# Byte offsets instead of row numbers in the tables that a routed expert layer is loaded by

## The chip, the cores and the metric

The kernel runs on one core of a Trainium2 chip. The metric is the device time of one execution in microseconds (us). The core's engines are TensorE (PE), VectorE (DVE), ScalarE (ACT), GpSimd (POOL) and SyncE (SP). SP computes nothing here: it waits on semaphores, reads numbers into its registers and issues transfers (DMAs).

## The reference

64 images of 96 by 96 are cut into 36 patches each, embedded in 128 features, and joined by a class token: 2368 tokens. One attention layer with eight heads follows, and then a two-level mixture of experts, the part that this change touches:

```python
logits1 = xt @ g1                                   # 8 groups
v1, i1 = jax.lax.top_k(logits1, 2)
logits2 = jnp.einsum('td,gde->tge', xt, g2)         # 8 experts in each group
v2, i2 = jax.lax.top_k(logits2, 2)
h = jax.nn.relu(jnp.einsum('td,gedh->tgeh', xt, W1) + b1)   # d = 128, hidden 256
y = jnp.einsum('tgeh,gehd->tged', h, W2) + b2
out = jnp.einsum('tgd,tg->td', jnp.einsum('tged,tge->tgd', y, c2), c1)
```

c1 and c2 are softmax weights that are zero for all but the picked groups and experts, so a token needs 2 x 2 = 4 of the 64 experts.

## The kernel before

Each engine has its own program; they meet at semaphores only. The program has three stages: embedding and attention, routing, and the experts with the final sum.

**Routing.** The 2368 tokens are 19 tiles of 128 rows, taken in three batches (tiles 0 to 4, 5 to 11, 12 to 18). DVE finds each token's four experts and its place in each expert's list (`route`). The DRAM tensor `x_dram` holds a region of CAP = 2432 rows for every expert, a row being 130 float32 numbers (520 bytes): the normed token, its index and its weight. POOL scatters the rows of each batch to their places with one indirect DMA for each tile and pick (line 550, 76 in all, semaphore `dispatched`).

**Filling.** An expert's list is processed in halves of 64 rows, so the last half must be padded. SP writes one block of 64 padding rows behind each of the 64 lists (`fill_rows`, line 324). The first row of each block comes from the table `fill_base` (64 int32 numbers in SBUF), which DVE writes in line 1061. Then SP issues the last four pieces of the expert weights `w` (line 383 by way of 399), and waits for `tiles_known`, `filled` and `dispatched` (lines 402 to 406).

**Experts.** There are 106 tiles of two halves, each half with an expert of its own. For tile j SP loads two blocks of 64 rows into slot j % 12 of the ring `xg` (line 417, 212 loads). Before it loads into a slot for the second time it waits until the result of the tile 12 earlier has been scattered (line 411). The first rows of the blocks stand in the table `tile_base`, which DVE writes in line 1097. The helper `numbers` (line 314) moves eight table entries at a time to SP's registers, once for every four tiles. PE then transposes the tile (line 863), multiplies with the two experts' W1 (line 870) and W2 (line 882); DVE copies the two experts' weights to a fixed place (line 1134), copies the transposed tile (line 1138) and does one of the four relus (line 1142); ACT does the other three (line 682) and weights the result (line 692); POOL scatters it to `y_dram` (line 559). In the end SP loads `y_dram` back (line 427), DVE and POOL add four picks to each token, and SP stores the result (line 434).

The order on SP is that of its program text: 64 fills, four weight loads, the waits, 212 block loads with 27 table reads among them, and then the final loads and stores. Nothing on SP overtakes anything else on SP.

Of the kernel before, what the change touches and what calls it, by code (L numbers as in the profile page):

```python
# [20 lines left out]
P = 128  # L21
# [20 lines left out]
EXPERTS = NG * NE  # L42
# [4 lines left out]
HALF = P // 2  # L47
# [7 lines left out]
CAP = TILES * P  # L55
FILL = EXPERTS * CAP
PICKED = T * PICKS
NOWHERE = 1 << 30
ROW = D + 2
GOT = 6  # L60
AT_ONCE = 8
SPLITS = 3
QUAD = 4
WIDE = 64
# [20 lines left out]
ALU = mybir.AluOpType  # L85
# [2 lines left out]
F32 = mybir.dt.float32  # L88
BF16 = mybir.dt.bfloat16
I32 = mybir.dt.int32  # L90
ds = bass.ds


def build(nc, patches, small, w_dram, b2_dram, out):
# [3 lines left out]
    with ExitStack() as ctx:  # L98
        def sb(name, shape, dt=F32):
            return ctx.enter_context(nc.sbuf_tensor(name, shape, dt))  # L100

        def sem(name):
            return ctx.enter_context(nc.semaphore(name))

        bank = [ctx.enter_context(nc.psum_tensor(f"bank{i}", [P, 512], F32)) for i in range(8)]


        bias_dram = nc.dram_tensor("bias_dram", [IMAGES, SPLITS, HEADS, TOK], BF16, kind="Internal").ap()
        x_dram = nc.dram_tensor("x_dram", [FILL + HALF, ROW], F32, kind="Internal").ap()
        y_dram = nc.dram_tensor("y_dram", [PICKED, D], F32, kind="Internal").ap()  # L110

        w = sb("w", [P, EXPERTS * W_COLS])
        b2 = sb("b2", [EXPERTS, D])
# [12 lines left out]
        expert_no = sb("expert_no", [P, EXPERTS])  # L128
        fill = sb("fill", [HALF, ROW])
# [8 lines left out]
        def at(shape, dt=F32):  # L138

            n = 1  # L140
            for s in shape[1:]:
                n *= s
            words = n if dt in (F32, I32) else -(-n // 2)
            a = arena[0:shape[0], used[0]:used[0] + words]
            used[0] += words
            assert used[0] <= arena_words, used[0]
            if dt != F32:
                a = a.bitcast(dt)
            if len(shape) > 2:
                names = "abcdef"[:len(shape) - 1]  # L150
                a = a.rearrange("p (" + " ".join(names) + ") -> p " + " ".join(names),
                                **{k: s for k, s in zip(names, shape[1:])})
            return a
# [5 lines left out]

        bias_words = SPLITS * GT  # L160
        x_sb = w[:, bias_words:bias_words + K_CHUNKS * GP * GROUPS_OF_IMAGES].rearrange("p (g c n) -> p g c n", c=K_CHUNKS, n=GP)
# [6 lines left out]
        cb_m = at([HEADS, GT])  # L168
        bias_parts = w[0:HEADS, 0:bias_words].bitcast(BF16).rearrange("p (r s t) -> p r s t", r=2, s=SPLITS)

# [23 lines left out]
        share = at([P, 2, 2, TILES * 2])  # L194
        pos_i = at([P, TILES, PICKS], I32)
        tile_expert = at([1, 2 * P], I32)
        tile_base = at([1, 2 * P], I32)
        fill_base = at([1, EXPERTS], I32)
        used_c = used[0]
# [27 lines left out]
        place = at([P, 2, LARGEST, PICKS])  # L227
        count_i = at([P, EXPERTS], I32)
        count_s = at([P, EXPERTS], I32)
        tiles_f = at([P, EXPERTS])  # L230
        tiles_end = at([P, EXPERTS])
        cmp = at([P, 2, EXPERTS])
# [3 lines left out]
        xg = at([P, RING, ROW])  # L236
# [31 lines left out]
        x_got = [sem(f"x_got{r}") for r in range(RING)]  # L268
# [43 lines left out]
        def numbers(eng, table, first, n, largest):  # L312

            _, v = nc.values_load_multi_w_load_instructions(  # L314
                table[0:1, first:first + n], engines=(eng.engine,), min_val=0, max_val=largest,
                skip_runtime_bounds_check_because="VectorE bounds what it writes to the table")
            return v

        def fill_rows(eng):

            for e in range(EXPERTS):
                if e % AT_ONCE == 0:
                    first = numbers(eng, fill_base, e, AT_ONCE, FILL - HALF)
                eng.dma_start(x_dram[ds(first[e % AT_ONCE], HALF)], fill[:, :]).then_inc(S["filled"], 16)  # L324

        def scatters_to(r):
            return -(-(EXPERT_TILES - r) // RING)
# [11 lines left out]
        def _(sp):  # L339
# [14 lines left out]
            def store_bias(g):  # L354
                sp.wait_ge(S["bias_split"], g + 1)
                for k in range(SPLITS):
                    sp.dma_start(bias_dram[g * GROUP:(g + 1) * GROUP, k].rearrange("b h t -> h b t"),
# [3 lines left out]
            def load_bias(q):  # L361
                sp.wait_ge(bias_stored[q % 2], (q // 2 + 1) * 16 * SPLITS)
                sp.dma_start(bias_row[0:2 * SPLITS, q % 2],
                             bias_dram[q * GROUP:(q + 1) * GROUP].rearrange("(q a) s h t -> (a s) q (h t)", a=2)
                             ).then_inc(bias_loaded[q % 2], 16)
# [26 lines left out]

            sp.wait_ge(S["counts_known"], 1)
            fill_rows(sp)


# [10 lines left out]
            for j in range(EXPERT_TILES):  # L407
                slot = j % RING
                if j >= RING:

                    sp.wait_ge(y_scattered[slot], j // RING * 16)
                if j % (AT_ONCE // 2) == 0:
                    n = min(AT_ONCE, (EXPERT_TILES - j) * 2)
                    first = numbers(sp, tile_base, j * 2, n, FILL)
                for x in range(2):
                    row = first[j % (AT_ONCE // 2) * 2 + x]
                    sp.dma_start(xg[x * HALF:(x + 1) * HALF, slot], x_dram[ds(row, HALF)]).then_inc(x_got[slot], 16)  # L417


            for r in range(RING):  # L420
# [10 lines left out]
            for i in range(TILES):  # L431
                n = P if i < TILES - 1 else LAST
# [459 lines left out]
        def _(dve):  # L892
            v = nc.vector
# [83 lines left out]
            def link(ins):  # L977
                n_r[0] += 1
                ins.then_inc(S["route"], 1)
                dve.wait_ge(S["route"], n_r[0])  # L980
# [18 lines left out]
            def route(b, i0, i1):  # L999
                n = i1 - i0  # L1000
# [40 lines left out]
                for k in range(2):  # L1041
                    last = v.scalar_tensor_tensor(out=pl[0][:, :, :, k], in0=lg, scalar=float(NE * CAP), in1=pl[0][:, :, :, k],
                                                  op0=ALU.mult, op1=ALU.add)
# [14 lines left out]

                if i1 == TILES:
                    dve.wait_ge(S["totals_mm"], 1)  # L1060
                    v.scalar_tensor_tensor(out=fill_base, in0=expert_no[0:1, :], scalar=float(CAP), in1=bank[5][0:1, 0:EXPERTS],
                                           op0=ALU.mult, op1=ALU.add).then_inc(S["counts_known"], 1)
                dve.wait_ge(S["rank_mm"], b + 1)
                rank = bank[6][:, 0:n * EXPERTS].rearrange("p (i g e) -> p i g e", g=NG, e=NE)
                for a in range(2):
# [9 lines left out]
            for b, (i0, i1) in enumerate(batches):  # L1075
                rows(b, i0, i1)
                route(b, i0, i1)
# [7 lines left out]
            for c in range(2):  # L1085
# [7 lines left out]
                                        op0=ALU.mult, op1=ALU.add))  # L1093
            v.tensor_scalar(tile_col[:, 2:4], tile_col[:, 2:4], float(FILL), None, ALU.min).then_inc(S["columns_ready"], 1)
            dve.wait_ge(S["columns_mm"], 1)
            v.tensor_scalar(tile_expert, bank[7][0:1, 0:2 * P], float(EXPERTS - 1), None, ALU.min)
            v.tensor_copy(tile_base, bank[7][0:1, 2 * P:4 * P]).then_inc(S["tiles_known"], 1)
            dve.wait_ge(S["tiles_known"], 1)

            sh2 = [share[:, 1, b, :].rearrange("p (i a) -> p i a", a=2).unsqueeze(3) for b in range(2)]  # L1100
# [50 lines left out]
            for i in range(TILES + 1):  # L1151
                if i < TILES:
                    n = P if i < TILES - 1 else LAST
# [5 lines left out]
                if i >= 1:  # L1159
                    k = i - 1  # L1160
                    n = P if k < TILES - 1 else LAST
# [35 lines left out]
```

## Time and profile before

| what | us |
|---|---|
| median of three runs | 498.54 (497.09 to 498.62) |
| the profiled execution | 498.19 |
| span of its trace, first to last instruction | 496.4 |
| busy in the span: PE, DVE, POOL, ACT | 330.6, 307.3, 262.3, 208.0 |
| SP issues the 64 fills | 237.6 to 284.1 |
| SP issues the 212 block loads | 287.0 to 454.9 |
| PE's first and last transposed expert tile start | 292.6 and 457.8 |

The times of the lower rows are counted from the start of the span. An engine named with a q (SPq) is its sequencer: register work and the issue of transfers, which are not counted as busy time. In a chain of waits each piece is followed back to what released it; "issue" is time in which the profile shows nothing to wait for. L324 is line 324 of the kernel before.

### The profile page before, as it was taken

What the parts mean: (1) busy time and instruction counts of PE and PEld (TensorE: products, weight loads), DVE (VectorE), ACT (ScalarE), POOL (GpSimd) and SP (SyncE); (2) the same over time, 40 slices, a digit from 0 to 9 for tenths busy, and PEclk for the clock granted to TensorE, in tenths of its full rate; (3) what the DMA queues carried; (4) which work ended last, traced back from release to release, by engine and by line L of the source; (5) the groups of instructions that cost most, each with busy time, mean ns of one, the idle gap of its engine ahead of it and who ended that gap; (6) DMA issues with size and microseconds to landing.
All of it is one profiled execution on the core that took longest, in us unless ns stands there. A gap on an engine that the chain in (4) does not pass through costs nothing.

```text
span 496.4 us, 12549 instructions
## 1 busy us (share of the span) xinstructions
PE 330.6 (67%) x4129; PEld 232.8 (47%) x4129; DVE 307.3 (62%) x925; ACT 208.0 (42%) x758; POOL 262.3 (53%) x306
## 2 busy tenths in 40 slices
PE   3999789999985051261147639988978788798100
PEld 2666367777763031030024327666656666576000
DVE  0344456666654987969751128877877787887262
ACT  1344355555544052250013216765656566665100
POOL 5075774444400047477777506756566566667341
PEclk9999999999985555555555559999999999999655
DMA  8800019666500001011333352333332222321491
GB/s 332 299 6 4 3 44 363 207 207 217 171 1 0 0 29 50 31 49 54 86 99 98 79 206 61 81 83 85 83 82 78 70 80 76 84 66 36 133 301 56
DMA packets 41483, 50.74 MB, mean 102 GB/s; under 512 B 10797, under 2 KB 31186, under 8 KB 41424
## 3 DMA queue, kind: packets, MB, share of 16 engines
q1 hardware_dynamic: 35600, 40.19, 26.4%
q0 software_dynamic: 5824, 9.80, 6.0%
q8 instruction: 32, 0.52, 0.5%
q14 instruction: 27, 0.22, 0.1%
HBM read 36.67 MB, written 15.36 MB: 105 GB/s over the span
## 4 chain that ended last, share of the span: by engine, by line
SPq 37%; PE 28%; DVE 12%; issue 9%; DMA 4%; ACT 4%; POOL 3%; POOLq 0%; DVEq 0%; ACTq 0%
SPq L417 25%; SPq L324 7%; PE bank L712 5%; SPq L314 4%; DMA arena<-y_dram 3%; PE bank L760 3%; PE bank L812 3%; PE bank L768 3%; PE bank L782 3%; PE bank L796 3%; PE bank L790 3%; PE bank L774 1%; DVE arena L1010 1%; ACT arena L649 1%; DVE arena L1017 1%
## 5 line engine op out<-in xcount | busy, mean ns | idle before, releaser
L559 POOL DMA_INDIRECT y_dram<-arena x106 | 106.0, 1000 | 76.3 <-ACT arena L692 46.3
L682 ACT ACTIVATE arena<-bank,arena 128x64 f32<-128x64 f32 x318 | 76.5, 311 | 73.7 <-PE bank L870 73.4
L1134 DVE COPY arena<-w 128x514 f32 x212 | 87.2, 454 | 30.0 <-PE bank L882 17.4
L870 PE MATMUL bank<-arena 128*64 128x64 f32 x1696 | 73.9, 231 | 1.3 <-DVE arena L1138 1.2
L550 POOL DMA_INDIRECT x_dram<-arena x48 | 46.7, 973 | 42.7 <-DVE arena L1071 28.4
L870 PEld LDWEIGHTS bank<-arena 128*64 128x64 f32 x1696 | 59.2, 140 | 14.6 <-DVE arena L1138 2.1
L882 PE MATMUL bank<-arena 128*64 128x128 f32 x848 | 65.6, 276 | 0.2 <-ACT arena L682 0.2
L513 POOL TENSOR_TENSOR arena<-arena,wp 128x592 f32<-128x592 f32 x32 | 38.1, 1193 | 35.6 <-PE bank L774 35.5
L863 PE MATMUL bank<-ident,arena 128*128 128x128 f32 x106 | 35.2, 334 | 31.6 <-DMA arena<-x_dram 31.4
L882 PEld LDWEIGHTS bank<-arena 128*64 128x64 f32 x848 | 45.4, 139 | 0.5 <-ACT arena L682 0.5
L692 ACT ACTIVATE arena<-bank,arena 128x128 f32<-128x128 f32 x106 | 39.9, 376 | 0.9 <-PE bank L882 0.5
L863 PEld LDWEIGHTS bank<-ident,arena 128*128 128x128 f32 x106 | 14.9, 141 | 52.0 <-DMA arena<-x_dram 32.2
L550 POOL DMA_INDIRECT x_dram<-w,arena x28 | 27.7, 990 | 13.6 <-issue 7.9
L908 DVE RECIPROCAL arena<-arena 128x296 f32<-128x296 f32 x8 | 16.0, 2004 | 30.0 <-ACT arena L591 30.0
L1142 DVE TENSOR_SCALAR arena<-bank,arena 128x64 f32<-128x64 f32 x106 | 29.2, 276 | 8.3 <-PE bank L870 8.3
L1138 DVE COPY arena<-bank 128x128 f32<-128x128 f32 x106 | 29.9, 282 | 7.1 <-PE bank L863 6.8
L712 PE MATMUL bank<-w,wp 128*128 128x288 f32 (+1 forms) x96 | 27.1, 436 | 8.4 <-DVE hT L896 8.4
L828 PE MATMUL bank<-arena,ones_b 128*128 128x448 bf16 (+1 forms) x3 | 2.4, 784 | 39.9 <-DVE arena L1031 39.9
L928 DVE TENSOR_REDUCE arena<-bank 128x8 f32<-128x296 f32 x32 | 14.9, 467 | 22.5 <-PE bank L774 22.5
L712 PEld LDWEIGHTS bank<-w,wp 128*128 128x128 f32 x96 | 19.7, 206 | 14.2 <-DVE hT L896 8.3
L760 PE MATMUL bank<-arena 128*64 128x296 f32 x128 | 22.4, 428 | 2.3 <-DVE bank L920 1.6
L612 ACT ACTIVATE ctxT<-bank 128x74 f32<-128x74 f32 x32 | 7.5, 234 | 36.1 <-PE bank L778 36.1
(171 smaller groups left out, 592.0 us busy)
## 6 DMA issues: line engine op xcount, KB each, us to landing
w<-w_in SPq DMA_DIRECT2D x32, 514.0 KB, 3.5
w<-patches_in SPq DMA_DIRECT2D x8, 864.0 KB, 5.4
arena<-x_dram SPq DMA_DIRECT2D x212, 32.5 KB
arena<-y_dram SPq DMA_DIRECT2D x18, 256.0 KB, 4.0
x_dram<-fill SPq DMA_DIRECT2D x65, 32.5 KB, 5.2
y_dram<-arena POOLq DMA_INDIRECT x106, 2.6
out<-arena SPq DMA_DIRECT2D x18, 64.0 KB, 3.5
x_dram<-arena POOLq DMA_INDIRECT x48, 2.4
```

The source lines that it names most:

```text
L417: sp.dma_start(xg[x * HALF:(x + 1) * HALF, slot], x_dram[ds(row, HALF)]).then_inc(x_got[slot], 16)
L513: g.tensor_tensor(km[:, r].rearrange("p a (h s) -> p a h s", h=HEADS), keys.unsqueeze(2).to_broadcast([P, 2, HEADS, TOK]), mix.to_broadcas ...
L550: g.indirect_dma_start(x_dram, bass.IndirectOffsetOnAxis(pos_i[0:n, i, k:k + 1], 0), rows4[b % 2][0:n, i - i0, k], None).then_inc(dispatch ...
L559: g.indirect_dma_start(y_dram, bass.IndirectOffsetOnAxis(xg[:, slot, D:D + 1].bitcast(I32), 0), y_sb[:, slot], None, bounds_check=PICKED - ...
L682: last = s.activation(hidT[:, k % 2, half, x * HALF:(x + 1) * HALF], bank[2 + k % 2][:, col:col + HALF], ACT.Relu, bias=w_now[:, k % 3, x, ...
L692: s.activation(y_sb[:, k % RING], bank[4 + k % 2][:, 0:D], ACT.Copy, scale=xg[:, k % RING, D + 1:D + 2]).then_inc(S["y_done"], 1)
L712: last = t.matmul(bank[0][:, 0:GP], wp[:, C_TOKW + c * P:C_TOKW + (c + 1) * P], x_sb[:, ds(i, 1), c].rearrange("p g n -> p (g n)"), start= ...
L760: t.matmul(bank[r][WIDE * a:WIDE * a + WIDE, 0:HS], queries(p, a), km[:, r, a], start=True, stop=True)
L863: t.transpose(bank[j % 2][:, 0:P], xg[:, j % RING, 0:D], ident[:, :]).then_inc(S["x_turned"], 1)
L870: last = t.matmul(out_[c * HALF:(c + 1) * HALF, col:col + HALF], w_now[:, k % 3, x, half * P + c * HALF:half * P + (c + 1) * HALF], xgT[:, ...
L882: last = t.matmul(bank[4 + k % 2][x * HALF:(x + 1) * HALF, 0:D], hidT[:, k % 2, half, x * HALF:(x + 1) * HALF], w_now[:, k % 3, x, W1_COLS ...
L1134: v.tensor_copy(w_now[:, j % 3, x], w[:, ds(e[x] * W_COLS, W_COLS)])
```

## The change

The tables `fill_base` and `tile_base` hold byte offsets (row number times 520) instead of row numbers. SP addresses `x_dram` through a flat view of bytes, in which a block is 64 x 520 bytes from the given offset. So the number that comes out of the table is the offset that the transfer needs, and no row number is multiplied with the row's size on SP. The SBUF side of each transfer is viewed as bytes too. On DVE the multiplication by 520 costs one instruction more for `fill_base`, with a semaphore step of its own (`link`) between the two; for `tile_base` a copy becomes a multiplication.

```diff
+ROW_BYTES = ROW * 4
...
+        x_bytes = x_dram.bitcast(U8).rearrange("r c -> (r c)")
+
+        def rows_at(byte):
+
+            return x_bytes[ds(byte, HALF * ROW_BYTES)].rearrange("(p c) -> p c", c=ROW_BYTES)
...
-                    first = numbers(eng, fill_base, e, AT_ONCE, FILL - HALF)
-                eng.dma_start(x_dram[ds(first[e % AT_ONCE], HALF)], fill[:, :]).then_inc(S["filled"], 16)
+                    first = numbers(eng, fill_base, e, AT_ONCE, (FILL - HALF) * ROW_BYTES)
+                eng.dma_start(rows_at(first[e % AT_ONCE]), fill[:, :].bitcast(U8)).then_inc(S["filled"], 16)
...
-                    first = numbers(sp, tile_base, j * 2, n, FILL)
+                    first = numbers(sp, tile_base, j * 2, n, FILL * ROW_BYTES)
...
-                    sp.dma_start(xg[x * HALF:(x + 1) * HALF, slot], x_dram[ds(row, HALF)]).then_inc(x_got[slot], 16)
+                    sp.dma_start(xg[x * HALF:(x + 1) * HALF, slot].bitcast(U8), rows_at(row)).then_inc(x_got[slot], 16)
...
-                    v.scalar_tensor_tensor(out=fill_base, in0=expert_no[0:1, :], scalar=float(CAP), in1=bank[5][0:1, 0:EXPERTS],
-                                           op0=ALU.mult, op1=ALU.add).then_inc(S["counts_known"], 1)
+                    link(v.scalar_tensor_tensor(out=cmp[0:1, 0], in0=expert_no[0:1, :], scalar=float(CAP),
+                                                in1=bank[5][0:1, 0:EXPERTS], op0=ALU.mult, op1=ALU.add))
+                    v.tensor_scalar(fill_base, cmp[0:1, 0], float(ROW_BYTES), None, ALU.mult).then_inc(S["counts_known"], 1)
...
-            v.tensor_copy(tile_base, bank[7][0:1, 2 * P:4 * P]).then_inc(S["tiles_known"], 1)
+            v.tensor_scalar(tile_base, bank[7][0:1, 2 * P:4 * P], float(ROW_BYTES), None, ALU.mult).then_inc(S["tiles_known"], 1)
```

## Rows read from the trace of the kernel before

**Rows 1.** The page, chain that ended last, by engine and by line.
```profile
SPq 37%; PE 28%; DVE 12%; issue 9%; DMA 4%; ACT 4%; POOL 3%; POOLq 0%; DVEq 0%; ACTq 0%
SPq L417 25%; SPq L324 7%; PE bank L712 5%; SPq L314 4%; DMA arena<-y_dram 3%; PE bank L760 3%; PE bank L812 3%; PE bank L768 3%; PE bank L782 3%; PE bank L796 3%; PE bank L790 3%; PE bank L774 1%; DVE arena L1010 1%; ACT arena L649 1%; DVE arena L1017 1%
```

**Rows 2.** SP's instructions of lines 417 and 324: duration ns min/median/max.
```profile
L417 SPq FUSED_REGOPS  x212: 37/37/42, 286.9 to 454.3; - x106
L417 SPq MOVE arena<-x_dram x212: 29/29/38, 286.9 to 454.3; - x106
L417 SPq DMA_DIRECT2D arena<-x_dram x212: 468/469/1757, 287.0 to 454.4; - x106
L324 SPq FUSED_REGOPS  x64: 37/37/47, 237.5 to 283.4; - x64
```

**Rows 3.** SP's instructions of line 383, whose address is fixed.
```profile
L383 SPq DMA_DIRECT2D w<-w_in x32: 340/341/577, 71.8 to 285.7; - x32
```

**Rows 4.** Chain of waits, 384 to 387 us: start, duration, what.
```profile
384.24 0.05 issue
384.29 0.04 SPq L417
384.32 0.04 issue
384.36 0.03 SPq L417
384.39 0.03 issue
384.42 1.28 SPq L417
...
385.89 0.47 SPq L417
```

**Rows 5.** Chain of waits, 286 to 427 us: the longest issue, three of SP's pauses.
```profile
294.85 0.35 issue
...
359.12 1.76 SPq L417
...
361.03 0.34 issue
...
426.41 0.34 issue
```

**Rows 6.** Chain of waits, 283 to 288 us.
```profile
283.58 0.47 SPq L324
...
286.31 0.53 SPq L314
```

**Rows 7.** Chain of waits, from 454 us on.
```profile
454.40 3.33 DMA arena<-x_dram
...
457.77 0.33 PE bank L863
```

**Rows 8.** Timeline of PE, transposes of expert tiles: start, duration, what, idle time before.
```profile
299.92 0.33 PE L863 MATMUL bank<-ident,arena 128*128 128x128 f32 x1
...
314.82 0.33 PE L863 MATMUL bank<-ident,arena 128*128 128x128 f32 x1
...
386.44 0.33 PE L863 MATMUL bank<-ident,arena 128*128 128x128 f32 x1 [1.12 <-DMA arena<-x_dram]
```

**Rows 9.** Waits, 299.9 to 454.4 us: total us, times, longest.
```profile
PEld bank L863 <- DMA arena<-x_dram: 30.7, 43, 1.8
```

**Rows 10.** DMA queues, 300 to 454 us: packets, MB, share of 16 engines.
```profile
q1 hardware_dynamic: 15518, 6.47, 18.7%
q0 software_dynamic: 3136, 4.87, 9.4%
q8 instruction: 19, 0.31, 0.9%
```

**Rows 11.** Busy time, count, granted clock, DMA share and GB/s of two stretches.
```profile
284.00:300.00 16.00, 6.51 (x69) 4.91 (x69) 4.52 (x15) 2.53 (x10) 1.00 (x1) 0.50 0.50 169
300.00:454.00 154.00, 132.23 (x2475) 101.08 (x2476) 122.12 (x396) 96.87 (x395) 98.06 (x98) 1.00 0.29 76
```

**Rows 12.** POOL's last scatter of the dispatch, and the scatters' time to landing.
```profile
280.94 0.90 POOL L550 DMA_INDIRECT x_dram<-arena  x1 [0.30 <-issue]
...
x_dram<-arena POOLq DMA_INDIRECT x28, 2.4
```

**Rows 13.** Timeline of DVE and POOL around the two tables.
```profile
236.38 0.21 DVE L1061 SCALAR_TENSOR_TENSOR arena<-expert_no,bank 1x64 int32<-1x64 f32 x1
...
241.01 0.19 DVE L1071 TENSOR_TENSOR arena<-arena 128x28 int32<-128x28 f32 x1
...
246.42 0.41 DVE L1096 TENSOR_SCALAR arena<-bank 1x256 int32<-1x256 f32 x1 [1.96 <-PE bank L838]
246.76 0.40 DVE L1097 CAST arena<-bank 1x256 int32<-1x256 f32 x1
246.66 0.98 POOL L550 DMA_INDIRECT x_dram<-arena  x1 [0.28 <-POOL arena L542]
```

**Rows 14.** The longest issue of a fixed-size block on SP, line 368.
```profile
L368 SPq DMA_DIRECT2D x_dram<-fill x1: 585/585/585, 20.4 to 20.4; - x1
```

More of the change, by code:

```diff
@@ L90 @@
 I32 = mybir.dt.int32
+U8 = mybir.dt.uint8
 ds = bass.ds
```

## The prediction

> **What bounds the kernel now.** I read the chain of waits first, because it names who sets the end. SP's sequencer holds 37% of it, line 417 alone 25%, and lines 324 and 314 another 11% [rows 1]. From 237 to 454 us the chain is therefore one engine issuing transfers, while the busiest engines in the table, PE and DVE, are followed, not followers. Next I read line 417's instructions: each of the 212 loads is three, a fused register operation of 37 ns, a move of 29 ns and the transfer's issue of 469 ns [rows 2]. With the gaps between them a load takes 0.66 us: 0.05 + 0.04 + 0.04 + 0.03 + 0.03 before the issue, 0.47 for it [rows 2, 4]. Over the whole stretch SP needs (454.40 - 287.00) / 211 = 0.793 us for a load [rows 2, 7], 1.59 us for a tile of two. The rest above 0.66 is 27 reads of the table (0.53 us and more [rows 6]), about 20 issues that last up to 1.76 us instead of 0.47 [rows 5], and some pauses of 0.34 us [rows 5].
>
> Then I ask whether the other engines could go faster than SP feeds them. Tiles 4 to 15 had their blocks in SBUF well ahead (the four first tiles were slow, at half clock [rows 11]), and PE took (314.82 - 299.92) / 11 = 1.355 us for each [rows 8]. From 300 us on PE waits for the blocks 43 times, 30.7 us in all [rows 9]. So the loads set the pace, and the engines have 1.59 - 1.355 = 0.23 us a tile to spare.
>
> **What goes from a load.** The change can only remove the register operation. The move carries the names of the load's two tensors, the register operation carries none [rows 2], and the weight loads with a fixed address show neither [rows 3]. I read that as: the move belongs to any transfer whose address lies in a register, and stays. From the start of the register operation to the start of the move is 384.29 to 384.36, 0.07 us [rows 4]; its 37 ns and a gap of some 35 ns make 0.072. I take 212 x 0.072 = 15.3 us. The wait for a slot of the ring (line 411) sits on one of these instructions and moves to the next; SP was never seen waiting there.
>
> **The long issues.** They come at every fifth tile. In the same stretch 19 instruction packets of 0.31 MB go over the DMA engines, 16 KB each, with 0.9% of 16 engines for 154 us, which is 22.2 / 19 = 1.17 us for one [rows 10]. The longest excess of an issue is 1.76 - 0.47 = 1.29 us [rows 5], about that. I conclude that one fetch of PE's instructions holds a DMA engine for 1.2 us, and that a load issued meanwhile is held with it. The fetches go by PE's tiles, so their number stays. How much they cost a faster SP has two bounds. If a load is held only while the packet passes, the faster sequence meets it half of 0.072 us earlier: 20 x 0.036 = 0.7 us lost. If three loads can be queued before SP is held, it comes there 3 x 0.072 earlier: 20 x 0.22 = 4.3 us. The excess fits the packet's length, so I take a value near the first: 1.0 us.
>
> The Trainium skill (Runtime: NRT & Kernel Launch, Instruction fetch mechanics) says that instructions are fetched in blocks of 16 KiB and that crossing a block's border is mostly hidden. The packet size agrees with [rows 10]; if the cost were hidden here too, the 1.0 us would be nothing and the sum 1 us faster.
>
> **SP's own pauses.** Five of 0.34 us fall in the loads, the first at 294.85 and the last at 426.41, one about every 33 us [rows 5]. If they go by SP's instruction count, one instruction of three less takes away a third: 0.6 us. The bounds are 0 and that.
>
> **The fills.** They lose the same 0.072 each, 64 x 0.072 = 4.6 us, and the last would be issued at 279.0 instead of 283.6 [rows 2, 6]. This gain is capped. After four weight loads SP waits for the last dispatch of POOL, which starts at 280.94 and lands 2.4 us later, at 283.3 [rows 12]. Today SP reaches the first read of `tile_base` at 286.31 [rows 6], so at most 286.3 - 283.4 = 2.9 us can be won; nothing, if the 2 MB of weights, now sent at 279 to 281 into POOL's last scatters, delay them by as much. The weights themselves land about 4.6 us earlier, which clears the way for the first blocks. I take 2.0 us.
>
> **DVE's extra work.** One more operation on 64 numbers costs 0.21 us [rows 13] before `counts_known`. The fills that wait for it have, by the last paragraph, 4.6 - 2.9 = 1.7 us of cover in POOL's dispatch. Behind it on DVE is the rest of the route, whose result is ready at 241.2, while POOL takes up that batch at 246.66 [rows 13]: 5 us of cover. The multiplication in place of the cast (0.41 beside 0.40 us [rows 13]) costs nothing; SP reads that table 40 us later. Without these covers it would cost 0.2 us.
>
> **Sum.** 15.3 + 0.6 + 2.0 - 1.0 = 16.9 us off the profiled execution's 498.19 gives 481.3. The median of the runs is 0.35 above that execution, so I say 481.5. Best ends together: 212 x 0.077 = 16.3, with 0.6 and 2.9, makes 19.8, or 478.5; worst: 14.8 + 0 + 0 - 4.3 = 10.5, or 488. PE would then transpose the last tile at about 441. Its own pace from tile 4 on would allow 299.92 + 101 x 1.355 = 436.8 at the latest start [rows 8], so the loads still come last, now by little. POOL needs 0.98 + 0.30 = 1.28 us for a tile and is covered by 1.59 - 0.16 = 1.43 as well.
>
> **Rivals.**
>
> 1. The move goes too. Then a load saves 0.13 to 0.14 us, SP's tile comes to 1.59 - 0.28 = 1.31 us, and PE's 1.355 becomes the bound: with a start some 2 to 4 us earlier, tile 105 at 433 to 435 instead of 457.8, so 473 to 475. Against it is the name on the move [rows 2].
>
> 2. The DMA path is the bound, not SP. The long issues [rows 5] would be its back-pressure, and what SP saves would come back as longer issues. Then only the start is won: 498.5 - 2 = 496.5, or all of it lost, 498.5. For it: blocks of 33 KB, some 0.8 us apart, late at every fifth tile [rows 8]. Against it: the engines are busy 29% of the time at 76 GB/s, and 50% at 169 GB/s just before [rows 11]; and after a long issue the next one takes 0.47 again [rows 4]. The Trainium skill (DMA: Bandwidth & Descriptors, Issuing engines are not separate DMA queues) gives the rule behind this rival: the sequencer's time to start a DMA is usually small relative to the DMA itself. Here the row speaks against it, as 0.66 of the 0.79 us a load are SP's own.
>
> 3. Slower: the byte view makes the issue dearer. A row becomes 520 elements instead of 130. If the issue grows with that, the price falls on the same 212 loads, and it decides from 0.072 us an issue. No row shows a transfer of bytes. The nearest bounds are SP's cheapest issue, 0.34 us for rows of 4 KB [rows 3], which says that the size doesn't matter, and its dearest for this block, 0.585 [rows 14]. At 0.585 a load pays 0.115 - 0.072 = 0.043 us more: 212 x 0.043 = 9 us, less 1 at the start, 506 to 507.
>
> 4. The register operation stays in some form (a copy, a check), at nearly its price. Then SP's loads are as they were: 498 to 499.
>
> **How the numbers follow.** My forecast has 0.76, rival 1 0.06, rival 2 0.07, rival 3 0.06, rival 4 0.05. The likeliest case alone spans 478 to 488. With rival 1 the range 473 to 488 holds 0.82; the cases above 488 are left out. Three runs of this kernel can tell a difference of about 0.3%, 1.5 us. Faster by more: 0.76 + 0.06 and half of rival 2, 0.855, so 0.86. Within: the other half and rival 4, 0.085, so 0.08. Slower: rival 3, 0.06.
>
> **What would show it.** In the profile of the changed kernel line 417 (and the fills') should have 212 moves and issues of 29 and 469 ns and no register operation, and loads should follow each other in 0.58 us. The first table read of the block loads should start at about 284 us, the last load at 437 to 440, with some 20 long issues still among them. PE's waits for blocks should fall from 30.7 to some 15 us. SP's share of the chain stays the largest. The prediction fails if the issue's median isn't 469 ns, if the move is gone, if the long issues grow in number or in length, or if PE's waits go to nothing because another engine paces the tiles at more than 1.43 us.

## The result, and the profile after

The changed kernel takes 492.66 us (median of 19 runs) and the kernel before 495.69 in the same 19 rounds: a ratio of 0.993, interval 0.991 to 0.995. It is faster by 3 to 4 us, where 16.9 were forecast, and lies above the range of 473 to 488. The profiled execution took 494.57 us with a span of 492.8, which is 3.6 us less than the span before.

SP's loads come first. These are the instructions of line 425 (417 before) and of the fills' line 332, with duration in ns as min/median/max; they answer to [rows 2].

```profile
L425 SPq MOVE arena<-x_dram x212: 29/29/38, 284.4 to 449.5; - x106
L425 SPq DMA_DIRECT2D arena<-x_dram x212: 468/545/1895, 284.5 to 449.6; - x106
...
L332 SPq DMA_DIRECT2D x_dram<-fill x64: 473/546/556, 236.8 to 281.1; - x64
```

The 276 register operations are gone and the moves stayed, as forecast. But the issue grew from 469 to 545 ns, by 76 ns, where the operation and its gap had taken 72. The chain of waits shows which issues grew (start, duration, what), to be held against [rows 4]:

```profile
301.57 0.55 SPq L425
302.11 0.05 issue
302.16 0.52 SPq L322
302.69 0.03 issue
302.71 0.03 SPq L425
302.74 0.04 issue
302.78 0.47 SPq L425
303.25 0.04 issue
303.29 0.03 SPq L425
303.32 0.03 issue
303.35 0.55 SPq L425
303.90 0.04 issue
303.93 0.03 SPq L425
303.96 0.03 issue
303.99 1.25 SPq L425
```

Here the reader is to look at the three plain issues. The one behind the table read (line 322) takes 0.47 us, those that follow an issue directly take 0.55. So it is in every group of eight (median 0.47 behind a read, 0.545 elsewhere, for the loads; 0.47 and 0.546 for the fills). From start to start the median is 0.64 us for loads and fills; it was 0.65 and 0.66, as in these two rows of the kernel before, which have the register operation between them:

```profile
385.89 0.47 SPq L417
386.54 0.47 SPq L417
```

What stays 0.64 us apart in the changed kernel is the ends. The issue behind the read ends at 302.78 + 0.47 = 303.25, the next at 303.35 + 0.55 = 303.90, although their starts are 0.57 apart. The issue behind the long one ends 0.65 us after it as well, at 305.89. An issue that comes early lasts longer, until some 0.64 us have passed since the end of the one ahead of it.

The times of the stages, from the two chains, add up to the 3.6 us:

| stage | before, us | after, us | gained |
|---|---|---|---|
| to SP's first read of `fill_base` | 236.69 | 235.96 | 0.73 |
| from there to the first read of `tile_base` | 49.62 | 47.91 | 1.71 |
| from there to the first block load | 0.69 | 0.62 | 0.1 |
| first to last block load | 167.40 | 165.06 | 2.3 |
| last block load to the end | 42.0 | 43.3 | -1.2 |

The first row is most likely drift, not the change: DVE reached the table's instruction 0.95 us earlier, ahead of anything that was changed, and the second instruction then cost its 0.22. These are DVE's two rows after, which answer to line 1061 in [rows 13]:

```profile
235.43 0.21 DVE L1069 SCALAR_TENSOR_TENSOR arena<-expert_no,bank 1x64 f32<-1x64 f32 x1
235.67 0.18 DVE L1071 TENSOR_SCALAR arena<-arena 1x64 int32<-1x64 f32 x1
```

In the last row of the table 0.8 of the 1.2 us lie ahead of PE's last transpose. It starts at 453.70, which is 4.15 us after the last block load; before it started 3.37 us after it (457.77, [rows 7]). The last four tiles follow each other in 1.31 us, at PE's own pace.

PE's waits for blocks, 299.9 to 449.6 us, against [rows 9], and the DMA queues, 300 to 450 us, against [rows 10]:

```profile
PEld bank L871 <- DMA arena<-x_dram: 27.7, 35, 2.0
```

```profile
q1 hardware_dynamic: 15286, 6.37, 20.0%
q0 software_dynamic: 3103, 4.85, 9.7%
q8 instruction: 19, 0.31, 0.9%
```

PE waits for blocks nearly as long as before, 27.7 us against 30.7. The loads still set the pace for most of the stage.

### The profile page after: what moved, and what is told of

Same layout as the page of the kernel before. It is cut to its first block, busy times and chain, and to the rows that moved or that the text cites. A ratio compares the mean times of both kernels' runs of the same rounds, so it can differ in the third digit from the quotient of the medians.

```text
span 492.8 us, 12274 instructions
## 1 busy us (share of the span) xinstructions
PE 330.2 (67%) x4129; PEld 232.7 (47%) x4129; DVE 307.8 (62%) x926; ACT 208.9 (42%) x758; POOL 263.6 (53%) x306
## 4 chain that ended last, share of the span: by engine, by line
SPq 38%; PE 30%; DVE 12%; issue 7%; DMA 4%; ACT 4%; POOL 3%; POOLq 0%; DVEq 0%; ACTq 0%
SPq L425 26%; SPq L332 7%; PE bank L720 5%; SPq L322 4%; DMA arena<-y_dram 3%; PE bank L768 3%; PE bank L820 3%; PE bank L776 3%; PE bank L790 3%; PE bank L804 3%; PE bank L798 2%; PE bank L782 1%; DVE arena L1018 1%; ACT arena L657 1%; DVE arena L1025 1%
## 5 line engine op out<-in xcount | busy, mean ns | idle before, releaser
L1143 DVE COPY arena<-w 128x514 f32 x212 | 88.5, 459 | 27.0 <-PE bank L890 16.2
L558 POOL DMA_INDIRECT x_dram<-w,arena x28 | 27.7, 990 | 13.6 <-issue 8.2
```

Source lines behind the costliest of these rows:

```text
L558: g.indirect_dma_start(x_dram, bass.IndirectOffsetOnAxis(pos_i[0:n, i, k:k + 1], 0), rows4[b % 2][0:n, i - i0, k], None).then_inc(dispatch ...
L1143: v.tensor_copy(w_now[:, j % 3, x], w[:, ds(e[x] * W_COLS, W_COLS)])
```

## Experiments

All kernels are measured against the kernel before, in the same rounds and on the same chip. The changed kernel's own ratio, 0.993, is from other rounds; a difference of half a per cent between two ratios is not told apart here.

**Is it the bytes?** The byte view alone, with row numbers in the tables and the multiplication left on SP.

```diff
-eng.dma_start(x_dram[ds(first[e % AT_ONCE], HALF)], fill[:, :])
+eng.dma_start(x_bytes[ds(first[e % AT_ONCE], HALF)], fill[:, :].bitcast(U8))
...
-sp.dma_start(xg[x * HALF:(x + 1) * HALF, slot], x_dram[ds(row, HALF)])
+sp.dma_start(xg[x * HALF:(x + 1) * HALF, slot].bitcast(U8), x_bytes[ds(row, HALF)])
```

> Two theories for the issue that grew from 469 to 545 ns. Floor: two issues of such a block can't start less than about 0.64 us apart, and an issue that comes early is held until then; in the kernel before, the register operation lay inside this time. Bytes: the byte view itself costs 76 ns an issue. This kernel has the byte view, but row numbers in the tables, so one multiplication stays ahead of each transfer. Floor: the issue is 0.47 us again, the interval 0.65 to 0.66, the time within 0.3% of the kernel before. Bytes: issue 0.545, interval 0.72 to 0.73, 185 loads x 0.075 = 14 us slower than before.

494.35 us (10 runs) against 497.84: 0.994, 0.990 to 0.997. Its instructions of the load's line:

```profile
L418 SPq ALU_OP  x212: 32/33/42, 285.0 to 450.3; - x106
L418 SPq MOVE arena<-x_dram x212: 29/29/38, 285.1 to 450.4; - x106
L418 SPq DMA_DIRECT2D arena<-x_dram x212: 468/474/1935, 285.2 to 450.5; - x106
```

The issue is back at 474 ns although the view is one of bytes, and the interval is 0.64 us. The bytes cost nothing. The expectation missed in one point: the interval was to stay at 0.65 to 0.66 and the time at that of the kernel before. One register operation of 33 ns with a gap of 0.02 us (ALU_OP) stands where one of 37 ns with a gap of 0.04 (FUSED_REGOPS) stood before, and it lies inside the 0.64. This kernel is level with the changed one: the arithmetic on SP could have stayed.

**Does the held time take in other work?** One instruction more ahead of each of the 212 loads, in the changed kernel and in the kernel before: a wait on semaphores that have long been reached. (Two semaphores are named for most loads; the profile shows one instruction of 0.02 us more for each load.) In the changed kernel:

```diff
                     row = first[j % (AT_ONCE // 2) * 2 + x]
+                    met = ("tiles_known", 1), ("counts_known", 1), ("spare_filled", 16), ("consts_made", 1)
+                    for n_, v_ in met[:1 + (x == 1 or j < RING or j % (AT_ONCE // 2) == 0)]:
+                        sp.wait_ge(S[n_], v_)
```

> The changed kernel with one instruction more ahead of each of the 212 block loads, a wait on semaphores that have long been reached (some 0.065 us with its gap). Floor: the issue shrinks by about what is added, to 0.47 to 0.49, the interval stays 0.64 to 0.65, and the time is that of the changed kernel within 2 us. Bytes: the issue stays at 0.545, the interval is 0.70, and the kernel is 212 x 0.065 = 14 us slower than the changed one.

494.91 us (10 runs) against 497.84: 0.995, 0.993 to 0.998.

```profile
L428 SPq DMA_DIRECT2D arena<-x_dram x212: 468/486/1709, 285.5 to 449.9; - x106
...
300.60 0.49 SPq L428
...
301.24 0.50 SPq L428
```

The issue shrank from 545 to 486 ns, by what the wait and its gap take, and the interval stayed at 0.64 us.

> The kernel before with the same instruction added. Both theories: the register operation already filled the floor, so the whole 0.065 us comes on top: issue 0.47, interval 0.72, 212 x 0.065 = 13.8 us slower than before, if the loads set the pace; less if some other engine does.

508.11 us (4 runs) against 497.84: 1.021, 1.015 to 1.027, 10 us slower where 13.8 were expected.

```profile
304.04 0.47 SPq L420
...
304.75 0.47 SPq L420
```

The interval is 0.71 us, so the wait costs 0.055 us and not 0.065. On the 185 loads without a table read ahead of them that is 10.2 us, about what was measured. So the loads do set the pace, and beyond 0.64 to 0.65 us each hundredth costs about its full price. Below, where loads follow each other directly, it costs and gives nothing.

**Whose are the 0.64 us?** Seven groups of eight transfers at the end of the changed kernel, all with fixed addresses.

```diff
+for k in range(8):
+    sp.dma_start(to[0, k, 0:64, 0:ROW], fill[:, :]).then_inc(P_, 16)
...
+for k in range(8):
+    sp.dma_start(to[1, k, 0:64, 0:ROW].bitcast(U8), fill[:, :].bitcast(U8)).then_inc(P_, 16)
...
+for k in range(8):
+    sp.dma_start(to[2, k, 0:32, 0:ROW], fill[0:32, :]).then_inc(P_, 16)
...
```

> The changed kernel with seven groups of eight transfers at its end, all with addresses fixed at build time: stores of 64x520 B as f32, of 64x520 B as bytes, of 32x520 B, of 128x512 B; loads of 64x512 B, of 128x512 B, of 64x4096 B. Floor: inside a group the start-to-start time of the first two groups is the same, whatever the type. If it is 0.64 us, the floor belongs to the shape; if it is near the 0.47 us of the weight loads, it belongs to the address in a register. Bytes: the second group is 75 ns an issue dearer than the first.

The issues, in the order of that list (the two times before the dash are the starts of the first and the last of eight):

```profile
L453 SPq DMA_DIRECT2D probe_dram<-fill x8: 467/597/597, 484.1 to 488.4; - x8
...
L455 SPq DMA_DIRECT2D probe_dram<-fill x8: 596/596/597, 489.1 to 493.5; - x8
...
L457 SPq DMA_DIRECT2D probe_dram<-fill x8: 421/421/583, 494.2 to 497.6; - x8
...
L459 SPq DMA_DIRECT2D probe_dram<-ident x8: 423/432/433, 498.1 to 501.4; - x8
...
L461 SPq DMA_DIRECT2D w<-y_dram x8: 500/597/604, 501.8 to 506.2; - x8
...
L463 SPq DMA_DIRECT2D w<-y_dram x8: 431/432/585, 506.9 to 510.3; - x8
...
L465 SPq DMA_DIRECT2D w<-w_in x8: 511/597/597, 510.8 to 515.2; - x8
```

With 64 rows an issue takes 597 ns and 0.61 to 0.63 us from start to start ((493.5 - 489.1) / 7 = 0.63), with 32 or 128 rows 421 to 432 ns and 0.47 to 0.49. (From end to end the medians are 0.64 us in all groups of 64 rows, and 0.46 to 0.48 for 32 and 128 rows.) The type, the direction and the length of a row (520, 512 or 4096 bytes) don't matter, and the fixed addresses here show the same spacing as the loads of the kernel, whose address lies in a register. These issues have no move ahead of them, and are longer than the 545 ns by about what a move and its gap take.

> The changed kernel with eight groups of eight loads at its end, fixed addresses, rows of 512 B: 64 rows to partitions 64 to 127; 16, 48, 80, 96 and 112 rows from partition 0; 64 rows as 64x2x64 numbers; 64 partitions with two rows each. The probe before gave 0.64 us from start to start for 64 rows and 0.47 for 32 and for 128. If the number of rows on an engine sets the floor, 48 lies between and 80 to 112 are as dear as 64 or dearer; if 64 is a case of its own, 48 and 96 show about 0.47. The order of bytes inside a row (64x2x64) should change nothing under either.

```profile
L452 SPq DMA_DIRECT2D w<-y_dram x8: 482/597/606, 485.8 to 490.1; - x8
...
L455 SPq DMA_DIRECT2D w<-y_dram x8: 415/420/584, 490.8 to 494.2; - x8
...
L458 SPq DMA_DIRECT2D w<-y_dram x8: 420/422/423, 494.7 to 497.9; - x8
...
L473 SPq DMA_DIRECT2D w<-y_dram x8: 607/607/654, 514.6 to 519.2; - x8
```

These are 64 rows on the upper partitions, then 16 and 48 rows (80, 96 and 112 gave 424, 426 and 427 ns, 64x2x64 gave 596), and last 64 partitions with two rows each. 64 partitions are a case of their own: 597 to 607 ns, where fewer and more rows take 420 to 427. Why that is so the runs don't show.

**Is it worth anything in the kernel?** From the thirteenth tile on each load brings 48 rows. The kernel leaves out the last 16 rows of each block, and `y_dram` is zeroed before the fills.

```diff
-sp.dma_start(xg[x * HALF:(x + 1) * HALF, slot].bitcast(U8), rows_at(row)).then_inc(x_got[slot], 16)
+m = HALF if j < RING else 48
+sp.dma_start(xg[x * HALF:x * HALF + m, slot].bitcast(U8), rows_at(row)[0:m]).then_inc(x_got[slot], 16)
```

> The changed kernel; from the thirteenth tile on each load brings 48 of its 64 rows (the last 16 of every block are left out, so a part of the tokens' results is missing), and y_dram is zeroed in SP's idle time before the fills. The probes gave 0.47 us from start to start for 48 rows, 0.64 for 64. If the 0.64 us is the bound of the changed kernel, an issue is 0.47 us again without any register operation, the interval 0.54 us, and 188 loads x 0.10 = 19 us go, until PE's own 1.355 us a tile stops it: 474 to 478. If the DMA path or another engine is the bound, the time stays above 488.

474.15 us (4 runs) against 498.10: 0.953, 0.949 to 0.957. SP's issues, and the waits of this kernel from 300 to 430 us:

```profile
L431 SPq DMA_DIRECT2D arena<-x_dram x212: 315/372/1980, 284.3 to 426.5; - x106
...
ACT arena L696 <- PE bank L884: 33.4, 96, 0.7
POOL y_dram L573 <- issue: 30.1, 95, 0.6
PEld bank L877 <- issue: 16.8, 98, 0.2
```

No engine waits for a block any more. PE is busy 129.6 of 130 us in that stretch. The other engines could indeed take tiles at 1.31 to 1.36 us, as forecast. The time is the one expected, but the loads got cheaper by more than that: an issue takes 0.37 us in the median and 0.32 behind a table read, not 0.47, and the ends are 0.465 us apart, not 0.54. So a block of 64 rows costs SP more in the issue itself as well as in the spacing. This run alone doesn't part the number of rows from the bytes, as 48 x 520 bytes in 0.465 us are 54 KB/us and 64 x 520 in 0.64 are 52; the probe with 64 rows of 4096 bytes, at the same 0.63 us as with 512, does.

> The control for the run with 48 rows: y_dram is zeroed in the same way, the loads keep their 64 rows. Every theory: the time of the changed kernel, within 2 us, and an interval of 0.64 us.

491.60 us (4 runs) against 498.10: 0.989, 0.984 to 0.993, with an interval of 0.64 us. Of the 24 us the 48 rows are worth 17.5 (491.60 - 474.15); the change with the zeroing is worth the rest.

**Fewer table reads.** 16 offsets in a read (`AT_ONCE_SP = 16` for the block loads).

> The changed kernel, with 16 offsets in each read of the table for the block loads, 14 reads instead of 27. An interval across a read is 1.22 us, against 0.64 without: 13 x 0.58 = 7.5 us less on SP if a read of 16 costs what one of 8 costs, half of that if it costs more by the number. The loads should end 7 us earlier and PE's waits for blocks should fall by the same; if another engine already paces the tiles, the time stays at that of the changed kernel.

493.57 us (5 runs) against 498.18: 0.990, 0.987 to 0.994, that is the changed kernel's time. The reads of line 323 on SP, 8 of them of eight numbers for the fills and 14 of sixteen:

```profile
L323 SPq TENSOR_LOAD <-arena x22: 297/970/1057, 236.9 to 448.1; - x22
```

A read of 16 takes 970 ns where a read of 8 takes 526: the cost goes by the number. 14 reads of 970 ns are 13.6 us and 27 of 526 are 14.2, so next to nothing of the 7.5 us came.

**The long issues.** PE's instructions thinned out by merging the eight multiplications by W1 of a tile into four.

```diff
-                        for c in range(2):
-                            last = t.matmul(out_[c * HALF:(c + 1) * HALF, col:col + HALF],
-                                            w_now[:, k % 3, x, half * P + c * HALF:half * P + (c + 1) * HALF],
+                        last = t.matmul(out_[:, col:col + HALF], w_now[:, k % 3, x, half * P:(half + 1) * P],
```

> The changed kernel, with the eight multiplications by W1 of a tile merged into four of twice the width: the same numbers, but some 35 PE instructions a tile instead of 51. If the long issues of SP come from fetches of PE's instructions (16 KB, 256 instructions), they come at every seventh tile instead of every fifth: 13 to 15 instead of 19 or 20, and the loads end some 4 us earlier. If they come by time or by number of loads, there are 19 or 20 again and the time is that of the changed kernel.

654.80 us (4 runs) against 498.18: 1.314. This is a miss of its own: PE was busy all the time at half clock, and became the bound.

```profile
300.00:340.00 40.00, 40.00 (x224) 34.18 (x224) 16.25 (x53) 14.16 (x52) 12.86 (x14) 0.50 0.17 39
340.00:600.00 260.00, 260.00 (x1447) 221.94 (x1446) 106.24 (x340) 92.53 (x340) 83.42 (x85) 0.50 0.16 39
```

Of the long issues it tells something all the same. In 300 us 14 instruction packets pass and 10 issues exceed 0.64 us, 8 of them beside a packet; by time, one in 8 us, there would have been 38. The direct evidence is in the changed kernel itself. Of the single microseconds from 300 to 450, 19 hold a packet of q8, the first of them 303 to 304:

```profile
q8 instruction: 1, 0.02, 8.2%
```

The packets stand at 303, 310, 317, 325, 332, 340 and so on, and the long issues start at 303.99, 310.96 and 317.58 (the first of them is the last line of the chain above). So it is with 17 of the 19 packets. The other two, in 372 to 373 and 428 to 429, fell beside a table read (372.45 to 372.97 and 428.38 to 428.95), and the issues behind them are longer by under 0.1 us only. One issue of 0.70 us, at 369.78, has no packet beside it.

**A version with the bound loosened.** ACT takes some loads over.

```diff
+        LEAD = 6
...
+        def by_act(j, x):
+            return x == 1 and j % 4 == 3 and j >= 2 * LEAD
...
+                    if by_act(j, x):
+                        continue
...
+                m = j + LEAD
+                if m < n and by_act(m, 1):
+                    act.wait_ge(y_scattered[m % RING], m // RING * 16)
+                    first = numbers(act, tile_base, m * 2 + 1, 1, FILL * ROW_BYTES)
+                    act.dma_start(xg[HALF:P, m % RING].bitcast(U8), rows_at(first[0])).then_inc(x_got[m % RING], 16)
```

> The changed kernel, where ACT reads one offset and issues the second load of every fourth tile from tile 15 on (23 loads), six tiles ahead of its own work. If the 0.64 us is SP's own, SP has 23 x 0.64 = 15 us less to do, and the time falls to 479 to 482, as ACT has the 0.9 us for each to spare. If it is the spacing of all such transfers of the core, whoever issues them, SP's issues around ACT's become longer and the time stays at 491 to 494.

484.31 us (4 runs) against 498.10: 0.972, 0.967 to 0.977. SP's issues stay at a median of 545 ns, so ACT's don't lengthen them, and its own take 494: the spacing is the issuer's. The same can be seen side by side in the last of the kernels below (issued by ACT, then by SP):

```profile
309.56 0.57 ACTq L695 DMA_DIRECT2D arena<-x_dram  x1
...
309.98 0.55 SPq L432
```

ACT's issue lies between 309.56 and 310.13, and SP's in that time still takes 0.55 us. The time is 2 us above what was expected, and PE no longer waits for blocks. The waits of ACT, 300 to 438 us, say what took their place:

```profile
ACT arena L702 <- PE bank L890: 31.3, 61, 2.4
ACT arena L702 <- DMA y_dram<-arena: 10.6, 6, 2.6
```

> The same with every second tile's second load on ACT (47 loads). SP's own: SP has 30 us less, and the tiles run at the pace of PE or of ACT, which has 0.98 + 0.45 = 1.4 us a tile to do: 476 to 482, no better or worse than one in eight. Shared spacing: 491 to 496.

488.13 us (4 runs) against 498.10: 0.980, 0.976 to 0.984, slower than one in eight. SP itself now waits for a free slot, 17.6 us in 13 places, and the chain is headed by `y_dram<-arena` transfers. More loads on ACT mean more places where ACT stands behind a scatter.

> As the run with 23 loads on ACT, but issued three tiles ahead instead of six. In that run PE no longer waited for blocks; ACT stood 10.6 us in six places ahead of such a load, until the result of the tile twelve earlier had been scattered. With three tiles' lead that scatter is three tiles older and has landed. If this wait is what kept that run from the 479 to 482 expected, the time falls by most of 10.6 us, to 475 to 479, where POOL or PE set the pace (1.31 to 1.355 us a tile). If SP's 189 loads are still the bound, it stays at 484.

480.34 us (6 runs) against 497.13: 0.965, 0.963 to 0.968, the fastest kernel that computes everything. ACT's waits for a scatter are gone and some of PE's for blocks are back (12.1 us in 24 places, 300 to 438 us); SP's loads head the chain again, with 25.5% of it. So it reached 480 and not the 475 to 479 expected: seven eighths of the loads are still spaced by 0.64 us.

## Why the prediction was wrong

**The step that failed** is "What goes from a load", its term of 212 x 0.072 = 15.3 us. The register operation did go, the move did stay, but a load that follows another directly became shorter by 0.013 us only. I took the sum of a load's pieces as its time: the issue's 469 ns would stay, and the operation ahead of it would come off. In fact two of SP's 64-row loads never end less than 0.63 us apart in these kernels, and mostly 0.64, and the kernel before stood at 0.65 to 0.66. The 0.072 us lay inside that time, except for 0.013. The issue's median of 545 ns instead of 469 is also the first of the signs that the prediction named for its failure. The runs that show it are the byte view with its multiplication, the added wait on either side of the 0.64 us, and the probes.

The load stage adds up as follows. 185 loads follow another one directly: 185 x 0.013 = 2.4 us. 26 come behind a table read, where the time since the last issue is long and nothing is held; there the whole 0.072 us were won (1.21 us from end to end before, 1.14 after): 26 x 0.072 = 1.9 us. Two pauses fewer give 0.7, and longer long issues take back 3.5. That leaves 1.5 of the measured 2.3 us; the other 0.8 is spread over many small differences.

A hint stood beside the rows that I read. The weight loads took 340 ns in the median [rows 3], but 0.43 us when one followed the other directly:

```profile
284.73 0.43 SPq L383
...
285.21 0.43 SPq L383
```

So an issue's duration did depend on what had been issued just before.

**Who sets the pace:** right. Loads head the chain before and after; 0.055 us more a load made the kernel 2.1% slower, 48 rows a load made it 4.7% faster. The pace of the others, 1.355 us a tile from [rows 8], held: (311.90 - 296.94) / 11 = 1.360 in the changed kernel. PE's waits for blocks were to fall to some 15 us and are 27.7, as the loads got hardly faster.

**The long issues:** the cause is borne out in time (17 of 19 packets have a long issue beside them), and the number nearly stayed: 19 issues over 0.6 us in the load stage before, 20 after. That the packet holds a DMA engine, and the load with it, is argued from its length and not shown. The loss was sized at 1.0 us between 0.7 and 4.3. Summed over the stage, what these issues took beyond the median grew from 12.7 us to 16.1, by 3.5. Whether the change did that is open: each kernel has one profile, and the kernels with the same spacing of 0.64 us lie between 11.4 us (with the zeroing) and 16.6 (with reads of sixteen). The Trainium skill (Runtime: NRT & Kernel Launch, Instruction fetch mechanics) calls the cost of crossing a 16 KiB block mostly hidden. Here PE's crossings are paid on SP, with these 12.7 and 16.1 us.

**SP's pauses:** right as far as the traces can tell. They go by SP's instruction count: five in the loads before, three after, and seven in the kernel before with a wait added, which has four instructions a load. Two of 0.34 us are 0.7 us, where 0.6 were forecast.

**The start:** 2.0 us forecast, 2.44 measured between the two first reads of `tile_base` (286.31 and 283.87), but by another way. The fills gave only 1.71 us instead of 4.6, so the cap that POOL's last scatter was to set was not reached: that scatter started at 280.32 and landed, by the 2.4 us of [rows 12], at about 282.7, and SP's waits came only at 283.7. The other 0.73 is drift less DVE's instruction.

**DVE's extra work:** 0.22 us on the way to `counts_known`, where I counted on cover in POOL's dispatch. As the cap wasn't reached, it wasn't covered but paid.

**The rivals.** Rival 3 named the symptom, a longer issue, and the wrong cause: the byte view is free. Rival 2 (0.07) came nearest, as what SP saved came back as longer issues and little more than the start was won, 496.5 forecast. It placed this in the DMA path's back-pressure. The long issues are not that, as they stand beside the instruction packets, and the path took eight times the bytes of a row at the same spacing in the probe, and a second engine's loads beside SP's in the kernel. Its rule, from the Trainium skill (DMA: Bandwidth & Descriptors, Issuing engines are not separate DMA queues), that starting a DMA is usually small beside the DMA, is not what binds here: starting them is the bound, and a second issuer took the kernel from 0.993 of the time before to 0.965.

## What to carry to other kernels

An issue's duration in the profile can contain waiting for the issue ahead of it, and the whole stage is then set by that spacing. Before you count instructions off an issuing engine, compare an issue that follows a pause with one that follows another directly, and time a few transfers of the same shape back to back. If the time from one issue's end to the next one's is at its floor, change the shape of the transfer or the engine that issues it, not the work between.

## What the runs showed of the hardware beside that

- Back to back from SP, transfers over 64 partitions start 0.61 to 0.66 us apart (0.64 to 0.65 from end to end), those over 16, 32, 48, 80, 96, 112 or 128 partitions 0.46 to 0.49 (0.46 to 0.48), with rows of 512 bytes as with 4096 for the 64.
- Behind a table read, with nothing held, an issue took 0.47 us for 64 rows and 0.32 for 48, both with the address in a register; the weight loads of 128 rows, with a fixed address, took 0.34 in the median [rows 3].
- A read of a table into registers took 526 ns for 8 numbers and 970 for 16 on SP, and 278 for one on ACT. The Trainium skill (DMA: Bandwidth & Descriptors, Latency and other measured facts) gives a floor of about 600 ns for such a load; here the reads of one and of eight numbers took less, and the measurement decides.
- Merging 64-column weights into 128-column ones left PE at a granted clock of 0.50, the lower of its two levels, from 300 to 600 us though it was busy throughout, after 20 us in which it had been busy for 9.9 at 0.50; in the kernel before the clock was at 1.00 from 300 us on, after 6.5 us busy in 16 at 0.50 [rows 11]. What decides it these runs don't say.
